# A decoder layer with a routed feed-forward: where the experts' results are summed

## The diff under test

The tiles' results are no longer stored apart. One tensor in memory, `total`, holds the residual sums of all tokens (and, behind them, rows for the empty slots). The sums of the first 11 shared units are stored into it by ScalarE's queue, one transfer of 256 KB for each pair. Each tile's rows are then added to it by accumulating indirect transfers; each tile waits until the tile before it has been added. At the end `total` is loaded into `acc` in four plain loads, each of four pairs, in the order 2, 0, 3, 1; the last five shared units add their results to the loaded sums. GpSimd's and VectorE's additions of the gathered rows are gone, and `FINISHED` and `NORMALIZED` are set anew.

```diff
-FINISHED = (0, 0, 3, 6, 9)
-NORMALIZED = (0, 0, 0, 4, 6)
+QUARTERS = 4
+QUARTER_ORDER = (2, 0, 3, 1)
+FINISHED = (0, 0, 4, 9, 14)
+NORMALIZED = (0, 0, 0, 4, 8)
...
-                for i in range(3):
-                    sp.wait_ge(y_stored[i], 16 * 2 * len(range(i, TILES, 3)))
-                sp.wait_ge(w_lo_done, split_count(AFTER_TILES - 1, 2))
-                for pair in range(PAIRS):
-                    if pair >= RING:
-                        sp.wait_ge(added, pair - RING + 1)
-                    load_picked(pair)
+                sp.wait_ge(y_added, 16 * 2 * TILES)
+                for g in QUARTER_ORDER:
+                    rows = slice(g * B // QUARTERS, (g + 1) * B // QUARTERS)
+                    sp.dma_start(acc[:, rows, :], totals[:, rows, :]).then_inc(total_loaded[g], 16)
...
+                    if 0 <= n - 2 < FIRST_TILE:
+                        pair = slice(2 * n - 4, 2 * n - 2)
+                        act.wait_ge(down_read, n - 1)
+                        act.dma_start(totals[:, pair, :], acc[:, pair, :]).then_inc(front_stored, 16)
...
+                        if n >= AFTER_TILES:
+                            dve.wait_ge(total_loaded[pair_of(n) * QUARTERS // PAIRS], 16)
                         pair = acc[:, 2 * pair_of(n):2 * pair_of(n) + 2, :]
                         dve.tensor_tensor(pair, src, pair, ALU.add).then_inc(down_read, 1)
                     else:
                         if i >= 3:
-                            dve.wait_ge(y_stored[i % 3], 16 * 2 * (i // 3))
+                            dve.wait_ge(y_added, 16 * 2 * (i - 2))
...
-                def add_picked(pair):
-                    dve.wait_ge(combined, pair + 1)
-                    dve.wait_ge(down_read, (pair if pair < FIRST_TILE else pair + TILES) + 1)
-                    rows = acc[:, 2 * pair:2 * pair + 2, :]
-                    dve.tensor_tensor(rows, picked[:, pair % RING, 0, :, :], rows, ALU.add).then_inc(added, 1)
-                    dve.wait_ge(added, pair + 1)
+                def moments(pair):
+                    dve.wait_ge(total_loaded[pair * QUARTERS // PAIRS], 16)
+                    if pair >= FIRST_TILE:
+                        dve.wait_ge(down_read, pair + TILES + 1)
...
-                def store_tile(i):
+                def add_tile(i):
+
                     pool.wait_ge(down_read, FIRST_TILE + i + 1)
                     pool.wait_ge(meta_done, 2 * i + 2)
+                    if i == 0:
+                        pool.wait_ge(front_stored, 16 * FIRST_TILE)
+                    else:
+                        pool.wait_ge(y_added, 16 * 2 * i)
                     for j in range(2):
                         pool.indirect_dma_start(
-                            out=scratch["routed"], out_offset=bass.IndirectOffsetOnAxis(ap=slot_place[:, i % METAS, j:j + 1], axis=0),
-                            in_=y_rows[:, i % 3, j, :], in_offset=None).then_inc(y_stored[i % 3], 16)
+                            out=scratch["total"], out_offset=bass.IndirectOffsetOnAxis(ap=slot_place[:, i % METAS, j:j + 1], axis=0),
+                            in_=y_rows[:, i % 3, j, :], in_offset=None, compute_op=ALU.add).then_inc(y_added, 16)
...
-                for pair in range(PAIRS):
-                    pool.wait_ge(picked_loaded[pair % RING], 16 * (2 * (pair // RING) + 3))
-                    first = picked[:, pair % RING, 0, :, :]
-                    pool.tensor_tensor(first, first, picked[:, pair % RING, 1, :, :], ALU.add).then_inc(combined, 1)
-                    if pair >= 3 and pair % 2 == 1:
-                        root(pair - 3)
-                root(PAIRS - 2)
+                for pair in range(0, PAIRS, 2):
+                    root(pair)
```

More of the change, by code:

```diff
@@ L47 @@
 GROUPS = B // GB
-RING = 6
+QUARTERS = 4
+QUARTER_ORDER = (2, 0, 3, 1)
 ROW = D + 2
 METAS = 4
-FINISHED = (0, 0, 3, 6, 9)
-NORMALIZED = (0, 0, 0, 4, 6)
+FINISHED = (0, 0, 4, 9, 14)
+NORMALIZED = (0, 0, 0, 4, 8)
 SCHEDULE = {
@@ L321, in step @@
                         after(sp, "sum", pair)
-                        sp.dma_start(scratch["x2_x3"][:, rows, :], x2_x3[:, :, :]).then_inc(done[job], 16)
+                        sp.dma_start(scratch["total"][0:P * B, :].rearrange("(p b) d -> p b d", p=P)[:, rows, :], x2_x3[:, :, :]).then_inc(done[job], 16)
                     elif job == "store_h2":
@@ L957, in phase_b @@
         y_rows = sb("y_rows", [P, 3, 2, D])
-        picked = w_raw[:, :, :, :].rearrange("p i k n -> p (i k n)").rearrange("p (r w b d) -> p r w b d", r=RING, w=2, b=2)
         place = sb("place", [P, B])
@@ L1012, in phase_b @@
         down_ready, down_read = sem("down_ready"), sem("down_read")
-        y_stored = [sem(f"y_stored{i}") for i in range(3)]
+        y_added, front_stored = sem("y_added"), sem("front_stored")
         route, route_max, route_exp, ratio_ready, ratio_exp = (
@@ L1018, in phase_b @@
         scattered = [sem(f"scattered{i}") for i in range(2)]
-        picked_loaded = h_loaded[0:RING]
+        total_loaded = [sem(f"total_loaded{g}") for g in range(QUARTERS)]
         meta_done = sem("meta_done")
-        combined, added, var_done, eps_b_done, rstd_b_done, norm_done, out_stored = (
-            sem(n) for n in ("combined", "added", "var_done", "eps_b_done", "rstd_b_done", "norm_done", "out_stored"))
+        var_done, eps_b_done, rstd_b_done, norm_done, out_stored = (
+            sem(n) for n in ("var_done", "eps_b_done", "rstd_b_done", "norm_done", "out_stored"))
         KINDS = ("w_gate", "w_up", "w_down")
@@ L1040, in split_count @@
             return kind + 1 if i is None else 3 + 3 * i + kind + 1
+        totals = scratch["total"][0:P * B, :].rearrange("(p b) d -> p b d", p=P)
         def low_products(k):
@@ L1068, in _ @@
                     load_rows(g)
-                for g in range(GROUPS):
-                    sp.dma_start(acc[:, g * GB:(g + 1) * GB, :], scratch["x2_x3"][:, g * GB:(g + 1) * GB, :])\
-                      .then_inc(acc_loaded, 16)
+                sp.dma_start(acc[:, 0:2 * FIRST_TILE, :], totals[:, 0:2 * FIRST_TILE, :]).then_inc(acc_loaded, 16)
                 def tile_rows(name, i):
@@ L1377, in read_down @@
                         if n == 0:
-                            dve.wait_ge(acc_loaded, 16 * GROUPS)
+                            dve.wait_ge(acc_loaded, 16)
+                        if n >= AFTER_TILES:
+                            dve.wait_ge(total_loaded[pair_of(n) * QUARTERS // PAIRS], 16)
                         pair = acc[:, 2 * pair_of(n):2 * pair_of(n) + 2, :]
@@ L1403, in finish @@
                     for pair in pairs:
-                        add_picked(pair)
+                        moments(pair)
                 choose()
@@ L1459, in second_choice @@
                     pool.wait_ge(scattered[0], 16 * GB * (g + 1))
-                    pool.tensor_scalar(h_rows[:, b, D], place[:, b], float(B * S), None, ALU.add).then_inc(pool_set, 1)
                     pool.tensor_copy(h_rows[:, b, D + 1], rows["w2"][:, b]).then_inc(pool_set, 1)
-                    pool.wait_ge(pool_set, 4 + 2 * g)
+                    pool.wait_ge(pool_set, 3 + g)
                 for g in range(GROUPS + 1):
@@ L1479, in read_meta @@
                         pool.wait_ge(down_read, FIRST_TILE + k + 1)
-                        pool.wait_ge(y_stored[k % 3], 16 * 2 * (k // 3 + 1))
+                        pool.wait_ge(y_added, 16 * 2 * (k + 1))
                     pool.tensor_copy(slot_weight[:, i % METAS, :], slot_rows[:, i % 2, :, D + 1]).then_inc(meta_done, 1)
@@ L1502, in _ @@
                     if i >= 2:
-                        store_tile(i - 2)
+                        add_tile(i - 2)
                     if i + 1 < TILES:
@@ L1506, in _ @@
                     routed_lo(n, 1)
-                store_tile(TILES - 2)
-                store_tile(TILES - 1)
+                add_tile(TILES - 2)
+                add_tile(TILES - 1)
                 def root(pair):
@@ L1534, in decoder @@
         "v1": nc.dram_tensor("v1_scratch", (B * S, D), F32, kind="Internal").ap(),
-        "x2_x3": nc.dram_tensor("x2_x3_scratch", (P, B, D), F32, kind="Internal").ap(),
         "h2": nc.dram_tensor("h2_scratch", (P, B, D), F32, kind="Internal").ap(),
         "slots": nc.dram_tensor("slots_scratch", (ROWS, ROW), F32, kind="Internal").ap(),
-        "routed": nc.dram_tensor("routed_scratch", (ROWS + 2 * B * S, D), F32, kind="Internal").ap(),
+        "total": nc.dram_tensor("total_scratch", (B * S + ROWS, D), F32, kind="Internal").ap(),
         "logit": nc.dram_tensor("logit_scratch", (P, B, E), F32, kind="Internal").ap(),
@@ L1606, in layout @@
         "route": route_constants(),
-        "empty": (np.eye(1, ROW, D) * np.arange(ROWS)[:, None]).astype(np.float32),
-        "place": (ROWS + np.arange(P)[:, None] + S * np.arange(B)).astype(np.float32),
+        "empty": (np.eye(1, ROW, D) * (B * S + np.arange(ROWS))[:, None]).astype(np.float32),
```

(1 more changed line is left out.)

## The computation

```python
topw, topi = jax.lax.top_k(probs, TOP_K)
topw = jax.nn.softmax(topw, axis=-1)
combine = jnp.sum(jax.nn.one_hot(topi, N_EXPERTS) * topw[..., None], axis=1)
shared = swiglu(h2, sh_gate, sh_up, sh_down)
...
eout = jnp.einsum('etf,efd->etd', jax.nn.silu(gate) * up, e_down)
spec = jnp.einsum('etd,te->td', eout, combine)
moe_out = (shared + spec).reshape(B, S, d)
return X + moe_out
...
x = _layernorm(x + ffn(x))
```

## Where the time went without the edit

| | before |
|---|---|
| median of 3 runs | 1254.48 us (1249.11 to 1257.69) |
| the profiled execution's own time | 1250.98 us |
| its span | 1249.2 us |
| PE busy | 1112.2 us (89%) |
| DVE busy | 846.7 us (68%) |
| ACT busy | 669.9 us (54%) |
| POOL busy | 586.5 us (47%) |
| read from and written to device memory | 130.51 MB, 54.28 MB |

### Profiler output for the unedited kernel

The page is one execution under the profiler, slowest core; times in us unless marked ns, Lnnn a source line. Parts: engine busy times, 40 slices in busy tenths (PEclk is TensorE's granted clock), DMA queues, the critical chain, the costliest instruction groups (busy, mean ns, idle before and its releaser), DMA issues. The chain is left out here.

```text
span 1249.2 us, 32134 instructions
## 1 busy us (share of the span) xinstructions
PE 1112.2 (89%) x12564; PEld 1048.3 (84%) x12564; DVE 846.7 (68%) x1351; ACT 669.9 (54%) x1312; POOL 586.5 (47%) x630
## 2 busy tenths in 40 slices
PE   4789999999999999999863879799999999999981
PEld 3678998898888898999753878699999999999981
DVE  2558887787787787778654533367767777676666
ACT  2236565556565656666652322256666666666544
POOL 3333442333432433433210367446776777676555
PEclk9899999999999999999985889799999999999995
DMA  7655554443554443440017522246666676667264
GB/s 221 128 103 103 104 112 99 99 111 64 110 120 95 103 103 55 85 95 19 19 36 269 221 86 92 86 149 239 210 230 237 226 247 221 240 216 238 88 206 168
DMA packets 288309, 176.58 MB, mean 141 GB/s; under 512 B 212976, under 2 KB 256752, under 8 KB 287536
## 3 DMA queue, kind: packets, MB, share of 16 engines
q1 hardware_dynamic: 277456, 148.90, 43.2%
q0 software_dynamic: 6816, 18.69, 4.2%
q10 hardware_dynamic: 3888, 6.95, 1.5%
HBM read 130.51 MB, written 54.28 MB: 148 GB/s over the span
## 5 line engine op out<-in xcount | busy, mean ns | idle before, releaser
L1365 DVE TENSOR_TENSOR prod<-silu,up 128x512 f32<-128x512 f32 x110 | 75.2, 684 | 162.9 <-ACT silu L1219 129.0
L1349 DVE TENSOR_TENSOR we_lo<-w_raw,we_hi 128x1024 fp32r<-128x1024 f32 x117 | 147.7, 1304 | 13.8 <-ACT we_hi L1203 10.8
L1486 POOL TENSOR_TENSOR act_lo<-prod,act_hi 128x512 fp32r<-128x512 f32 x78 | 100.6, 1289 | 99.9 <-ACT act_hi L1226 99.9
L1494 POOL DMA_INDIRECT routed_scratch<-y_rows,slot_place x78 | 134.8, 1728 | 21.2 <-issue 14.5
L1219 ACT ACTIVATE silu<-gate 128x512 f32<-128x512 f32 x110 | 64.9, 590 | 130.5 <-PE up L1150 101.7
L1203 ACT ACTIVATE we_hi<-w_raw 128x1024 fp32r<-128x1024 f32 x117 | 118.0, 1049 | 18.9 <-DMA w_raw<-in_w_down 18.5
L1226 ACT ACTIVATE act_hi<-prod 128x512 fp32r<-128x512 f32 x110 | 69.6, 632 | 89.9 <-DVE prod L1365 86.4
L873 POOL TENSOR_SCALAR var_eps_z<-mean_var_z 128x2 f32<-128x2 f32 x16 | 3.1, 192 | 238.4 <-DVE mean_var_z L726 238.4
L552 ACT ACTIVATE p3t<-psum 128x512 f32<-128x512 f32 x128 | 73.8, 597 | 42.4 <-PE psum L502 42.2
L1453 POOL DMA_INDIRECT slots_scratch<-h_rows,slot_index x64 | 65.8, 1028 | 52.1 <-PE up L1150 33.1
L818 DVE TENSOR_REDUCE max<-psum 128x16 f32<-128x2048 f32 x32 | 73.2, 2286 | 11.6 <-PE psum L495 11.5
(11 more groups left out here) (259 smaller groups left out, 3405.5 us busy)
## 6 DMA issues: line engine op xcount, KB each, us to landing
w_raw<-in_w_gate SPq DMA_DIRECT2D x40, 512.0 KB
w_raw<-in_w_up SPq DMA_DIRECT2D x40, 512.0 KB
w_raw<-in_w_down SPq DMA_DIRECT2D x40, 512.0 KB
slots_scratch<-in_empty SPq DMA_DIRECT2D x39, 258.0 KB, 3.8
slot_rows<-slots_scratch SPq DMA_DIRECT2D x39, 258.0 KB
w_raw<-routed_scratch SPq DMA_DIRECT2D x32, 256.0 KB, 3.9
x_t<-in_x_t SPq DMA_DIRECT2D x16, 256.0 KB, 4.5
x_res<-in_x SPq DMA_DIRECT2D x16, 256.0 KB, 3.1
```

The costliest lines, as they stand in the source:

```text
L1349: dve.tensor_tensor(w_lo[:, kind, :], w_raw[:, use % 2, kind, :], w_hi[:, kind, :].bitcast(F32), ALU.subtract).then_inc(w_lo_done, 1)
L1365: dve.tensor_tensor(prod[:, h, :], silu[:, h, :], up[h][:, :], ALU.mult).then_inc(prod_done, 1)
L1486: pool.tensor_tensor(act_lo[:, n % 2, h * FH:(h + 1) * FH, :], prod[:, h, :].rearrange("p (f n) -> p f n", f=FH), act_hi[:, n % 2, h * FH: ...
L1494: pool.indirect_dma_start(out=scratch["routed"], out_offset=bass.IndirectOffsetOnAxis(ap=slot_place[:, i % METAS, j:j + 1], axis=0), in_=y ...
```

## On the chip

The kernel needs nearly the same time, 0.31% less.

| | before | after |
|---|---|---|
| median of 20 runs each | 1251.92 us (1245.4 to 1258.62) | 1248.59 us (1241.14 to 1251.51) |
| ratio to before | 1 | 0.9969, 95% interval 0.9954 to 0.9984 |
| profiled execution's span | 1249.2 us | 1245.4 us |
| PE busy | 1112.2 us | 1116.4 us |
| DVE, ACT, POOL busy | 846.7, 669.9, 586.5 us | 833.5, 669.9, 557.4 us |

A forecast was written before the change was run, and what follows sets the result against it. TensorE and weight waits were taken to bound the tiles, gathering of routed results the end, then ScalarE. Terms -8.6 + 1.5 + 3 = -4.1 us gave 1250 us, 8 times in 10 between 1238 and 1276 us.

The forecast's parts named there:

- The end of the kernel: After the tiles: without gathering loads and additions ScalarE is the limit, 12 pairs at 1.50 us, ending 8.6 us earlier.
- 1.5 us of delay of the shared units by the loads: After the tiles: loads start only after the last tile's results, holding up VectorE and TensorE; estimated cost 1.5 us.
- The four loads: At the end: 4 MB in four pieces at some 200 GB/s take about 20 us, ending well before the last PSUM sums.
- The accumulation: In the tiles: accumulating transfers also read what they write, 0.2 us on each of some 15 weight waits, costing 3 us.
- The wait of each tile for the tile before: In the tiles: becomes the tile period only if accumulating transfers are slow under load; no cost in the sum.
- the strongest way to the other side: In the tiles: adds over 6 us beyond 3.5 us of issues cost some 78 us, 1325 us; no separate chance given.
- The front stores: Ahead of the tiles: the stores lie beside idle queues, no cost in the sum.

## Looking back

### Why the prediction came out right, and which of its terms did not

The change made the kernel 0.31% faster (ratio 0.9969, interval 0.9954 to 0.9984; medians 1251.92 and 1248.59 us), and 1250 us, 4.1 us less than before and most likely within 1%, was forecast. The main cause is a gain after the tiles of 13.9 us (78.7 to 64.9 us from the first shared matmul after the tiles to the end, 64.7 to 65.3 us in all seven kernels that have the new end), of which nearly three quarters were given back earlier: by the accumulating transfers, which lengthen the 39 tiles (365.4 to 369.7 us in the two traces), and by a later start of the first tile (805.0 to 810.9 us). The gain at the end and the cost in the tiles were foreseen, and each was sized too small; the later start was not foreseen. The end gained 6.8 us more than forecast and the stages ahead of it lost 7.1 us more, so that the total came out (4.1 us forecast, 3.9 us measured) is luck.

**The end of the kernel: mechanism right, size off.** Forecast were 8.6 us less, since ScalarE would become the limit with 12 pairs of 1.50 us, and 1.5 us of delay of the shared units by the loads: 7.1 us in all. ScalarE did become the limit, 12 pairs in 17.7 us. But the delay has the wrong sign. The forecast kept the start of those 12 pairs where it was before, 47.3 us after the first shared matmul (1217.81 less 1170.48 us), and added 1.5 us; they started after 44.7 us (1225.24 less 1180.55 us). ScalarE's waits for GpSimd's roots, 13.4 us in the kernel before and 0.8 us after, stood between its work for the shared units as well: one of 2.2 us lay just ahead of its last two rounds for them. With the waits gone ScalarE began its last step for these units 44.2 instead of 46.8 us after their first matmul, and the last sums left PSUM after 51.3 instead of 54.3 us. That earlier start and the pairs' pace make 4.5 us of the 6.8 us missed. The other 2.2 us are the time from ScalarE's last normalization to the end of the span, 4.7 us before and 2.5 us after; why is open, for it was 2.5 us too in the kernel before with accumulating stores, which kept the loads and the additions. With GpSimd's additions alone left out of the kernel before, and all 32 gathering loads kept, this stage fell from 78.7 to 74.9 us (ratio 0.9971, 0.9945 to 0.9996): for these 3.8 us it was the additions in front of the roots, not the loads, that counted. How the other 10 us divide between VectorE's additions, the loads and the new order in which the pairs are finished was not tried. The four loads, taken at 200 GB/s and 20 us, ran at twice that, and VectorE waited 0.30 us for the first.

**The accumulation: right, a little small.** Forecast were 3 us, as 0.2 us on each of some 15 waits for weights. In the trace there are 15 such waits on the chain of waits instead of 12, of 7.00 instead of 6.74 us in the mean, and the tiles take 4.3 us more; the waits' sum grew by far more than that, 24 us, so it is no measure of the cost. That the accumulation itself does it is shown by the kernel before with its stores made accumulating and no wait added (its last loads read another tensor of the same size): 1.0036 times its time (1.0016 to 1.0056), 4.5 us, and tiles of 370.5 us. Of the eleven kernels traced, the five with plain stores took 364.9 to 367.5 us for the tiles, the six with accumulation 369.7 to 375.2 us, 5.7 us more in the mean. The load is seen in the queue of the indirect transfers, whose share of the DMA engines rose from 7.4 to 16.8% between 812 and 1170 us. The Trainium skill, "DMA: Bandwidth & Descriptors", section "Issuing engines are not separate DMA queues", states that transfers issued by different engines all run on the same 16 DMA engines and interleave there. The trace agrees: the weights come from SyncE's queue, and the waits for them on the chain grew from 6.74 to 7.00 us when GpSimd's transfers took more.

**The wait of each tile for the tile before: no cost, as the sum had it.** The forecast named it as the strongest way to the other side, 1325 us, if an add took over 6 us beyond the 3.5 us of its tile's two issues. It came close: an add under load lands 6.7 us after the start of its issue, and three tiles in a row, issued from 929.08, 938.08 and 947.68 us on, took 5.6, 6.0 and 4.6 us beyond their issues. GpSimd does wait, 68.1 us in all; but TensorE's period of a tile went only from 9.37 to 9.48 us (365.4 and 369.7 us over 39). With the tiles added to two sums in turn, so that each waited only for the tile two before, the wait was 0.2 us and the tiles still took 369.7 us; with the next tile's places read ahead of the add GpSimd's wait fell to 22.0 us and the ratio was 0.9973. The wait is spent where GpSimd has time: its waits for ScalarE fell from 99.9 to 41.3 us. It can't simply be dropped: the Trainium skill, "DMA: Bandwidth & Descriptors", section "Rules for kernel authors", states that an accumulating transfer reads its destination and writes it later, so that another write in between is lost, and asks for a wait on the earlier one's semaphore. No run here shows a loss: where several tiles' rows went to one sum a wait stood between them, and the accumulating stores without a wait had a row of their own for each.

**The front: the step that failed.** The front stores were taken to be free, and no cost shows: added alone to the kernel before they gave 1.0003 (0.998 to 1.0026). But the whole front was taken as unchanged, and the first tile started 5.8 us later. In eleven traces this start goes with gaps of TensorE in the front units, in which it waits for nothing that the profile shows (9.6 to 13.9 us with the old front, 12.6 to 18.7 us with the changed one). GpSimd, whose scatters wait for these units, waited for them 0 us among its scatters before and 13.4 us after, and the first tile waits for the last scatter. The six kernels with the changed front (one GpSimd operation fewer for each of eight groups, one load of the sums in place of eight) start the first tile 5.9 us later in the mean than the five with the old one, 4.8 us of it after the first matmul of the front units. Putting both back into the changed kernel gave 126.5 us from that matmul to the first tile, against 133.3 us in the changed kernel and 126.4 us before, and a ratio of 0.9955 (0.9934 to 0.9975) against 0.9969; so some 5 us are likely but not shown in the times, and what makes the gaps is open. The stages' means add up to -13.9 + 5.7 + 5.9 = -2.3 us, the two traces to -3.8 us, against -3.9 us (-5.8 to -2.0 us) measured.

### What to carry to other kernels

Replacing a gather and its additions by accumulating transfers moves work from the engines to the DMA engines: worth it where the end of the kernel waits for the engines, paid for in every stage where loads are the limit, so price it there with the share of the queue, not with its bytes. A serial wait between such transfers is harmless as long as the engine that waits has slack within a period; here GpSimd had it, with less than half of it left. And where a change gains after and before a point, cut both traces at that point: a total that fits the forecast can be the sum of errors.

### What the runs showed of the hardware

The same 9.44 MB of rows took 7.4% of the 16 DMA engines between 812 and 1170 us as plain indirect stores, in 3456 packets, and 16.9% as accumulating ones, in 10368 packets; the profile's bytes do not grow with it. The four loads of 1 MB at the end, alone on the engines, ran at 414 to 431 GB/s in four slices of 1.9 us: of the DMA view of the kernel after from 1170 to 1246 us in 40 slices,

```profile
GB/s 0 30 82 26 0 25 67 54 0 69 66 3 12 80 54 211 414 427 431 427 302 0 13 0 56 212 146 138 0 0 178 213 161 138 185 219 148 138 199 77
```

VectorE's addition of a pair's rows at the end, in the kernel before, took 0.66 to 0.69 us 13 times out of 16, and 1.35 to 1.74 us the three times that it ran beside GpSimd's additions; with those left out all 16 took 0.66 to 0.69 us. One of the three (timeline of the kernel before):

```profile
1230.69 1.73 DVE L1393 TENSOR_TENSOR acc<-w_raw,acc 128x512 f32<-128x512 f32 x1 [0.27 <-POOL w_raw L1524]
```

And TensorE lost 9.6 to 18.7 us in gaps of up to some 2 us among the front units, in every kernel, while GpSimd scattered tokens beside them; in the same stretch the granted clock went to 0.50, 1.2 GHz, after TensorE's busy time had fallen. GpSimd's wait of 7.24 us for TensorE, up to 736.88 us, lies in this stretch. Of the kernel after (core 0: us, busy us of PE, PEld, DVE, ACT and POOL with instructions, granted clock, DMA share, GB/s):

```profile
715.00:720.00 5.00, 5.00 (x45) 5.00 (x44) 2.35 (x6) 1.30 (x3) 3.72 (x6) 1.00 0.29 104
720.00:725.00 5.00, 2.79 (x19) 2.34 (x18) 1.11 (x2) 0.63 (x1) 3.78 (x5) 1.00 0.41 145
725.00:730.00 5.00, 2.63 (x9) 1.41 (x9) 0.00 (x0) 0.00 (x0) 3.73 (x4) 0.61 0.30 106
730.00:735.00 5.00, 3.75 (x18) 3.50 (x17) 2.32 (x5) 1.96 (x4) 0.00 (x0) 0.50 0.07 26
735.00:740.00 5.00, 5.00 (x39) 5.00 (x39) 1.77 (x3) 1.23 (x2) 2.13 (x3) 0.86 0.21 75
```
